# Products in slabs of five tiles, with two blocks of gathered rows held, in a two-layer feature-cross kernel

## What was changed

A slab is now one half of 512 columns of up to five tiles that share a tile of `next_h`; VectorE makes it with two instructions of 5 x 256 columns (layer 1) or one of 3 or 4 x 512 (layer 0). The ring has four slabs, and a slab's low parts are written over its products. The tiles that are multiplied in three passes are chosen anew (9 of 20 and 2 of 7), and the pairs of layer 0 differ a little. Rows and ids have two buffers, and GpSimd begins 8 gathers of the next block before it waits for the landing of the last. The two reduces over dimensions become additions of halves; the odd half of `cur1` is taken out of PSUM by VectorE, which adds it to the even half, and no more by ScalarE. The perceptron runs once for two blocks, with 256 columns. SyncE issues the loads in another order and waits for products made. The core of the diff:

```diff
-RING = 9
-SPLIT = [[1, 3, 4], [2, 7, 9, 12, 14, 16, 18], [2, 4, 7, 9, 12, 14, 16, 18]]
+GROUPS0 = [[(0, 1), (1, 2), (2, 3), (3, 4)], [(0, 2), (1, 3), (2, 4)]]
+GROUPS1 = [[(t, u) for t in range(XT)] for u in range(HT)]
+SPLIT0, SPLIT1 = [2, 0], [2, 2, 3, 2]
+BLOCK = phase(1, 0) + phase(0, 0) + phase(1, 1) + phase(0, 1)
+SLOTS, HIGHS, LAG = 4, 2, 2
...
+        ring_at = -(-nc.sbuf_base // 32) * 32
+        prod = sb("prod", [PART, SLOTS, XT, BANK])
+        low = nc.alloc_sbuf_tensor_at("low", [PART, SLOTS, XT, BANK], fp32r, offset=ring_at)
+        ids_now = sb("ids_now", [PART, 2, FIELDS], u32)
+        emb = sb("emb", [PART, 2, FIELDS * DIM])
...
-            with pool.Fori(2, BLOCKS) as b:
-                pool.wait_ge(gathered, GATH_SEM * (b - 1))
-                load_ids(b)
-                pool.wait_ge(transposed, b - 1)
-                gather(b, lambda f: gathered)
+            for g in range(1, PAIRS):
+                pool.wait_ge(transposed, 2 * g - 1)
+                pool.wait_ge(ids_in[1], 16 * g)
+                gather(1, begun, lambda f: gathered[1])
+                if g < PAIRS - 1:
+                    pool.wait_ge(gathered[0], GATH_SEM * g)
+                    load_ids(2 * g + 2, 0)
+                gather(1, rest, lambda f: gathered[1])
+                if g < PAIRS - 1:
+                    pool.wait_ge(transposed, 2 * g)
+                    pool.wait_ge(ids_in[0], 16 * (g + 1))
+                    gather(0, begun, lambda f: gathered[0])
+                    pool.wait_ge(gathered[1], GATH_SEM * (g + 1))
+                    load_ids(2 * g + 3, 1)
+                    gather(0, rest, lambda f: gathered[0])
...
+            def multiply(slab, i, n, tiles, h=None):
+                if not (isinstance(n, int) and n + i < SLOTS):
+                    dve.wait_ge(used, n + i + 1 - SLOTS)
+                slot, many, at = i % SLOTS, len(slab.group), slab.bank * BANK
+                if h is None:
+                    (t, u), cols = slab.group[0], slice(at, at + BANK)
+                    nc.vector.tensor_tensor(prod[0:K0, slot, 0:many, :], tiles[0:K0, t:t + many, cols],
+                                            tiles[0:K0, u:u + many, cols], ALU.mult).then_inc(made, 1)
+                    return
+                u = slab.group[0][1]
+                for piece in range(0, BANK, PIECE):
+                    cols = slice(at + piece, at + piece + PIECE)
+                    last = nc.vector.tensor_tensor(
+                        prod[:, slot, :, piece:piece + PIECE], tiles[:, :, cols],
+                        h[:, u:u + 1, cols].broadcast_to([PART, XT, PIECE]), ALU.mult)
+                last.then_inc(made, 1)
+
+            def subtract(slabs, i, slot, part, k):
+                slab = slabs[i]
+                tiles = slice(len(slab.group) - slab.split, len(slab.group))
+                rows = K0 if slab.layer == 0 else PART
+                dve.wait_ge(high_made, k + 1)
+                nc.vector.tensor_tensor(low[0:rows, slot, tiles, :], prod[0:rows, slot, tiles, :],
+                                        high[0:rows, part, 0:slab.split, :].bitcast(fp32),
                                         ALU.subtract).then_inc(low_made, 1)
...
+            def halve_direct(b):
+                dve.wait_ge(cur0_ready, 2 * b + 2)
+                nc.vector.tensor_tensor(direct[:, 0:512], direct[:, 0:512], direct[:, 512:1024],
+                                        ALU.add).then_inc(direct_half, 1)
...
-            def sum_cur1(b):
...
-                nc.vector.tensor_reduce(
-                    feat_a[:, :], cur1[:, :, :].rearrange("l p (d b) -> l b (p d)", d=DIMS),
-                    AX.X, ALU.add).then_inc(feat_a_ready, 1)
+            def add_odd(b, end):
+                dve.wait_ge(used, end)
+                dve.wait_ge(cur1_even, b + 1)
+                nc.vector.scalar_tensor_tensor(cur1[:, :], acc1[:, :], 0.0, cur1[:, :],
+                                               ALU.max, ALU.add).then_inc(cur1_both, 1)
+
+            def halve_cur1(b):
+                dve.wait_ge(cur1_both, b + 1)
+                nc.vector.tensor_tensor(cur1[:, 0:512], cur1[:, 0:512], cur1[:, 512:1024],
+                                        ALU.add).then_inc(cur1_half, 1)
...
+            def sum_cur1(b, at, pairs, odd):
+                dve.wait_ge(cur1_quarter, b + 1)
+                if not odd and not fixed(pairs, 0):
+                    dve.wait_ge(m1_done, pairs)
+                nc.vector.tensor_tensor(feat_a[:, at:at + PART], cur1[:, 0:128], cur1[:, 128:256],
+                                        ALU.add).then_inc(feat_a_ready, 1)
```

More of the change, by code:

```diff
@@ L28 @@
 from concourse import mybir
+from collections import namedtuple
 from contextlib import ExitStack
@@ L56 @@
[L56 to L95, removed]
-    else:
[L97 to L100, removed]
@@ new lines, with whole, parted @@
+MOST = 3
+PAIRS0 = [pair for group in GROUPS0 for pair in group]
+def whole(group, n):
+    return group[:len(group) - n]
+def parted(group, n):
+    return group[len(group) - n:]
+WHOLE0 = [pair for g, n in zip(GROUPS0, SPLIT0) for pair in whole(g, n)]
+PARTED0 = [pair for g, n in zip(GROUPS0, SPLIT0) for pair in parted(g, n)]
+WHOLE1 = [pair for g, n in zip(GROUPS1, SPLIT1) for pair in whole(g, n)]
+PARTED1 = [pair for g, n in zip(GROUPS1, SPLIT1) for pair in parted(g, n)]
+Slab = namedtuple("Slab", "layer p bank group split first last")
@@ new lines, in phase @@
+def phase(layer, p):
+    groups, split = (GROUPS0, SPLIT0) if layer == 0 else (GROUPS1, SPLIT1)
+    if layer == 0:
+        order = [(g, bank) for bank in range(2) for g in range(len(groups))]
+    else:
+        order = [(g, bank) for g in range(len(groups)) for bank in range(2)]
+    return [Slab(layer, p, bank, groups[g], split[g], g == 0, g == len(groups) - 1) for g, bank in order]
+PROLOGUE = phase(0, 0) + phase(0, 1)
+BLOCK = phase(1, 0) + phase(0, 0) + phase(1, 1) + phase(0, 1)
+LAST = phase(1, 0) + phase(1, 1)
@@ L115, with splits @@
+N0, N1 = len(phase(0, 0)), len(phase(1, 0))
+N_FIRST, N_BLOCK = len(PROLOGUE), len(BLOCK)
+EVEN, NEXT_0, ODD, NEXT_1 = 0, N1, N1 + N0, 2 * N1 + N0
+SLOTS, HIGHS, LAG = 4, 2, 2
+def splits(slabs):
+    return sum(slab.split > 0 for slab in slabs)
+K_FIRST, K_BLOCK = splits(PROLOGUE), splits(BLOCK)
+assert N_FIRST % SLOTS == N_BLOCK % SLOTS == 0
+assert K_FIRST % HIGHS == K_BLOCK % HIGHS == 0
 TCH = 5
@@ L334, in body @@
-                if more_h and x_is_stored:
-                    load_shift(x_next, 0)
[L336 to L342, removed]
+                made_1, made_2 = value(slab_at(b, NEXT_0)), value(slab_at(b, ODD))
+                made_0, made_3 = value(slab_at(b, 0)), value(slab_at(b, NEXT_1))
@@ new lines, in body @@
+                if first:
+                    store_h(1, 2)
+                    load_x(0, 1)
+                    sp.wait_ge(h_stored[1], 16)
+                    load_h(1)
+                    store_x(X_BLOCK, 1)
+                if more_h:
+                    sp.wait_ge(x_stored, x_stores)
+                    sp.wait_ge(made, made_0)
+                    load_shift(x_next, 0)
+                if not first:
+                    store_h(1, relus_odd)
+                    sp.wait_ge(h_stored[1], stores_odd)
+                    load_h(1)
@@ L351, in body @@
                     store_x(x_after, emb_blocks)
[L352 to L359, removed]
+                if more_h:
+                    sp.wait_ge(made, made_3)
+                    load_x(x_next, 1)
+            body(0, context=(0, 0), first=True)
@@ L361, in _, with gather @@
+            body(1)
+            with sp.Fori(1, PAIRS - 1) as g:
+                body(2 * g, context=(g, sp.snap(g * PAIR)))
+                body(2 * g + 1)
+            body(BLOCKS - 2, more_x=False, context=(PAIRS - 1, BATCH - PAIR))
+            body(BLOCKS - 1, more_x=False, more_h=False)
         @block.gpsimd
         def _(pool):
[L363 to L370, removed]
-                for f in range(FIELDS):
+            def gather(p, fields, rows_in):
+                for f in fields:
@@ L380, in _, with load_ids @@
-            gather(0, lambda f: first_rows[f // 8])
+            def load_ids(b, p):
+                pool.dma_start(ids_now[:, p, :], ids[:, bass.ds(b * FIELDS, FIELDS)]).then_inc(ids_in[p], 16)
+            begun, rest = range(8), range(8, FIELDS)
+            pool.wait_ge(first_ids_in[0], 16)
+            gather(0, range(FIELDS), lambda f: first_rows[f // 8])
+            pool.wait_ge(first_ids_in[1], 16)
+            gather(1, begun, lambda f: gathered[1])
             for c in range(TCH):
@@ L455, in round_high @@
-            def round_high(phase, b, rows=PART, only=None):
-                n, k, slot, part = begins(phase, b)
-                for i, c in enumerate(SPLIT[phase[0]]):
-                    if only is not None and c not in only:
-                        continue
-                    act.wait_ge(made, n + c + 1)
```

(217 more changed lines are left out.)

469 lines of the change are left out of this document (152 added, 317 removed).

## The computation

```python
e = stack([tbl_f[ids[:, f]] for f in range(39)], axis=1)       # [2048, 39, 16]
z0 = einsum('bid,bjd->bdij', e, e).reshape(B, 16, 39 * 39)
cur0 = relu(einsum('bdk,kl->bld', z0, W0))                     # 128 channels
next_h, direct0 = split(cur0, 2, axis=1)                       # 64 and 64
z1 = einsum('bid,bjd->bdij', e, next_h).reshape(B, 16, 39 * 64)
cur1 = relu(einsum('bdk,kl->bld', z1, W1))                     # 128 channels
z = sum(concatenate([direct0, cur1], axis=1), axis=-1)         # over the 16 dimensions
h = concatenate([z, dense_ctx], axis=1)                        # 64 + 128 + 16
h = relu(h @ W_top1 + b_top1); h = relu(h @ W_top2 + b_top2)
y = h @ W_top3
```

## Where the time went without the edit

| what | value |
|---|---|
| median of three runs | 1784.99 us |
| span of the profiled execution (the one that the rows are of) | 1780.5 us |
| TensorE matmul busy | 1506.3 us (85%) |
| VectorE busy | 1445.8 us (81%) |
| ScalarE busy | 498.1 us (28%) |
| GpSimd busy | 1327.6 us (75%) |
| chain that ended last | GpSimd's gathers 71%, issue 11%, TensorE 11%, DMA 4% |
| gathers (L372) | 624 of 2114 ns, 1318.8 us |
| products of layer 1 (L528) | 384 instructions, 729.2 us |
| subtractions (L538) | 336 instructions, 409.3 us |

### One profiled run, no edit

One profiled execution on the slowest core, in us unless ns is written; L12 is line 12 of the kernel. 1 busy time (PEld: TensorE's weight loads), 2 busy tenths in 40 slices (PEclk: granted clock), 3 DMA queues, 4 the chain that ended last, 5 costly groups with the idle time before them and its releaser, 6 DMA issues.

```text
span 1780.5 us, 16823 instructions
## 1 busy us (share of the span) xinstructions
PE 1506.3 (85%) x4784; PEld 873.7 (49%) x4784; DVE 1445.8 (81%) x922; ACT 498.1 (28%) x596; POOL 1327.6 (75%) x643
## 2 busy tenths in 40 slices
PE   0369598997979889797997979799797988979998
PEld 0135354554545545454553545455454554545555
DVE  1377698796979969697996969889696996969995
ACT  0122132232323323232332323223232332323322
POOL 7778788797978979797897978879797897940000
PEclk9979799898989989898998989999898998989998
DMA  3759477674657757476774647776465775646730
GB/s 88 162 130 207 105 170 169 151 163 110 161 141 169 168 134 169 104 160 146 179 168 109 164 105 162 169 167 156 111 160 130 169 168 136 160 110 157 169 83 1
DMA packets 112746, 255.46 MB, mean 143 GB/s; under 512 B 23674, under 2 KB 54266, under 8 KB 112724
## 3 DMA queue, kind: packets, MB, share of 16 engines
q1 hardware_dynamic: 92244, 249.72, 58.5%
q0 software_dynamic: 20448, 5.45, 3.2%
q10 hardware_dynamic: 32, 0.01, 0.0%
HBM read 236.47 MB, written 18.62 MB: 143 GB/s over the span
## 4 chain that ended last, share of the span: by engine, by line
POOL 71%; issue 11%; PE 11%; DMA 4%; POOLq 0%; ACT 0%; DVE 0%
POOL emb L372 71%; PE acc L700 10%; DMA emb<-in_tbl,ids_now 2%; DMA ids_now<-in_ids 2%; PE ps_m L739 0%; PE ps_m L729 0%; DVE feat_a L596 0%; PE ps_m L725 0%; PE ps_m L747 0%; ACT cur L414 0%; POOLq L126 0%; POOLq L386 0%; PE ps_t L673 0%; ACT hid L435 0%; POOLq L378 0%
## 5 line engine op out<-in xcount | busy, mean ns | idle before, releaser
L372 POOL DMA_INDIRECT emb<-in_tbl,ids_now x624 | 1318.8, 2114 | 222.9 <-issue 187.3
L700 PE MATMUL acc<-prod,w_sb 128*128 128x512 f32 (+1 forms) x2112 | 992.4, 609 | 20.5 <-DVE prod L528 13.7
L528 DVE TENSOR_TENSOR prod<-tile_x,tile_h 128x2048 f32<-128x2048 f32 (+1 forms) x384 | 729.2, 1925 | 13.6 <-PE acc L700 11.1
L700 PEld LDWEIGHTS acc<-prod,w_sb 128*128 128x128 f32 (+1 forms) x2112 | 404.8, 194 | 410.3 <-issue 379.3
L465 ACT ACTIVATE high<-prod 128x1024 fp32r<-128x1024 f32 (+1 forms) x336 | 355.5, 1058 | 830.6 <-DVE prod L528 677.7
L538 DVE TENSOR_TENSOR low<-prod,high 128x1024 fp32r<-128x1024 f32 (+1 forms) x336 | 409.3, 1218 | 194.8 <-ACT high L465 193.9
L700 PE MATMUL acc<-high,w_high 128*128 128x512 f32 (+1 forms) x672 | 343.1, 592 | 0.0
L528 DVE TENSOR_TENSOR prod<-shift_x 117x1024 f32<-117x1024 f32 (+1 forms) x127 | 247.9, 1971 | 92.9 <-DMA shift_x<-x_dram 63.1
L673 PE MATMUL ps_t<-ident_sb,emb 128*128 128x128 f32 (+1 forms) x80 | 22.2, 433 | 243.0 <-DMA emb<-in_tbl,ids_now 243.0
L700 PE MATMUL acc<-high,w_low 128*128 128x512 f32 (+1 forms) x672 | 212.4, 398 | 0.0
L700 PE MATMUL acc<-low,w_high 128*128 128x512 f32 (+1 forms) x672 | 209.3, 393 | 3.2 <-DVE low L538 3.2
(11 more groups left out here) (26 smaller groups left out, 208.3 us busy)
## 6 DMA issues: line engine op xcount, KB each, us to landing
tile_x<-x_dram SPq DMA_DIRECT2D x160, 512.0 KB, 7.9
shift_x<-x_dram SPq DMA_DIRECT2D x465, 156.0 KB
tile_h<-h_dram SPq DMA_DIRECT2D x128, 512.0 KB, 11.9
emb<-in_tbl,ids_now POOLq DMA_INDIRECT x624, 2.3
h_dram<-next_h SPq DMA_DIRECT2D x32, 256.0 KB, 4.1
x_dram<-emb_t SPq DMA_DIRECT2D x30, 256.0 KB
tile_x<-x_dram SPq DMA_DIRECT2D x15, 156.0 KB
x_dram<-emb_t SPq DMA_DIRECT2D x32, 56.0 KB
```

The lines of the kernel that those rows point to most:

```text
L372: nc.gpsimd.indirect_dma_start(out=emb[:, f * DIM:(f + 1) * DIM], out_offset=None, in_=tables[f], in_offset=bass.IndirectOffsetOnAxis(ap=i ...
L528: nc.vector.tensor_tensor(prod[0:rows, slot:slot + many, :], a, b, ALU.mult).then_inc(made, many)
L700: last = nc.tensor.matmul(acc[:, cols], stationary, moving[:, cols], start=(c == 0), stop=(c == COUNT[phase[0]] - 1))
```

## On the chip

Change in run time: -9.6%.

The kernel takes 1614.49 us (1609.79 to 1615.59) in place of 1784.49 us in the same sessions: ratio 0.9043, 95% interval 0.9028 to 0.9059, some 170 us less. The span of the profiled execution is 1613.8 us. From its page: busy time by engine, the chain that ended last, and the groups of the gathers and of layer 1's products.

What follows compares the result with a forecast made beforehand. The prediction took GpSimd's gathers to set the old period of 105.8 us a block; at 92 us a block, 14 periods save 193 us, so about 1590 us, range 1535 to 1690.

Steps and rivals of the forecast that it cites:

- What set the period before: GpSimd's embedding gather, not the arithmetic, sets the period: blocks of gathers begin 105.8 us apart while transposes wait for rows.
- What makes it shorter: Next block's gathers begin without drain, load of ids and transposes between blocks, old rows still held: 89 to 95 us.
- The other route: Gathers wait for VectorE's instruction boundaries; products of 1280 elements give more: 77 us for 39, 97 with one 20 us wait.
- The arithmetic's own time: TensorE and VectorE need nearly the same time in the old kernel: 105.8 less 234.7/14, or 89 us a block.
- That arithmetic hardly moves: Slabs keep elements, reduces become adds of some 2.3 us, VectorE takes one eviction: both engines near 89 to 90 us.
- The sum: Over the run, 14 periods of 105.8 less 92 us save 193 us, giving about 1590 us.
- The likeliest case: A block takes 92 us, within 89 to 95, for about 1590 us in all.
- The strongest way to the other side: Many short adds replace reduces and each bring a 20 us gather wait: some 110 us a block, about 1845 us; slower 0.11.

## Review

### Why the prediction was right, and where its steps were not

**The main cause.** The kernel is 170 us faster because GpSimd's gathers left the path that sets the period. With one gather a block in place of 39 the old kernel took 1563.6 us instead of 1785, so they cost it 222 us; with the same cut the new kernel took 1612.4 us instead of 1614.5, so they cost it nothing that its runs can tell. Of the 222 us, some 50 were lost again to waits between TensorE and VectorE: the new kernel with one gather a block fell from 1612.4 to 1562.5 us when the low parts were made one slab earlier, with the same work.

**What set the period before.** The prediction said the gathers, at 105.8 us a block. That was right, as the 222 us show.

**What makes it shorter.** The prediction put first that the next block's gathers begin without the wait for the last rows to land, the load of ids and the transposes between two blocks, since two blocks are held. This was the wrong part of the change. The new kernel with the old serial order of the gathers took 1618.0 us, 3.5 us more, hardly clear of the spread; the old kernel with two blocks held took 1703.5 us, with 100.2 us a block and TensorE still waiting for rows. Holding two blocks thus gives 82 us where gathers are slow and next to nothing where they are quick. The other route, which the prediction had as a caution, is the one that suffices: beside the new arithmetic the gathers pass sooner. The mean gather fell from 2114 to 1592 ns, and one block's 39 took 82.9 us to issue, 14.6 us of it a single held gather; the prediction had 77 us for a block without such a wait and 97 us with one of 20 us. Products in pieces of 5 x 256 columns are one part of this: with slabs in one piece of 5 x 512 the mean was 1995 ns and the time 1655.7 us. They are not enough alone: with the same pieces, but the low parts made one slab earlier and VectorE hardly ever held by a full ring, the mean was 1977 ns and the time 1665.1 us. The shares of the other parts of the new arithmetic (sums by halves, perceptron over two blocks) were not tried one by one; between the old arithmetic with two blocks held (1703.5 us) and the new one with slabs in one piece (1655.7 us) they are 48 us together.

**The arithmetic's own time.** The prediction took 89 us a block for the old arithmetic, from 105.8 less all waits for rows divided by 14. That was 1.6 us short: with one gather a block the old kernel's TensorE was full at 90.57 us a block. Two errors meet in it. All waits had been divided by the blocks of the steady part, those of the first block's rows too (52.0 us of TensorE's waits for rows fell in the first 60 us). In one steady block of the old kernel, from transposes to transposes, TensorE idles for only 12.5 of 106 us and is busy for 93.46 us. But those 93.46 us are more than the work: behind TensorE's wait for rows, which ends at 1053 us, the mean granted clock is 0.78 for 13 us (1.00 is the level of 2.4 GHz, 0.5 that of 1.2):

```profile
1053.00:1159.00 106.00, 93.46 (x299) 54.30 (x299) 90.02 (x56) 31.00 (x37) 89.97 (x40) 0.93 0.64 149
1053.00:1066.00 13.00, 12.83 (x36) 7.18 (x37) 7.43 (x6) 5.11 (x7) 8.84 (x6) 0.78 0.22 54
```

By an estimate from the second line, 13 us at 0.78 lose 2.9 us, and 93.46 less 2.9 comes out at the 90.57 us that the other run measured at a clock of 1.00. So a block's wait for rows cost TensorE some 3 us more than the wait itself.

**That arithmetic hardly moves.** The prediction expected 89 to 90 us of VectorE and of TensorE again, and no term for waits between the two. The work did hardly move: VectorE was busy 192.0 of 200 us in a period of 93.07 us, or 89.3 us a block. But the period is neither engine's work. The sum of busy times left out that a ring of four slabs, with low parts made two slabs late, leaves the engines little room: from 200 to 1400 us VectorE waited 49.6 us for a free slab and TensorE at least 24.5 us for low parts. With low parts one slab earlier and no more than one gather a block, a block took 90.2 us.

**The sum.** The likeliest case was 92 us a block and 1590 us in all; the run gave 93.07 and 1614.5. Over the sum's 14 periods the 1.07 us are 15 us of the gap of 24; the other 9 us lie outside these periods, in the start or the end, and no run splits them. The 92 was reached for another reason than the one measured: it stood for gathers that just fall behind, while the gathers had some 10 us to spare in a block and the two engines set the time. That it came so near is in part luck.

**The strongest way to the other side.** The prediction feared that the short adds each bring a wait of 20 us, and gave 110 us a block for two more such waits; its own terms, 77 us and three waits of 20 us, make 137, less idle time that it didn't size. The adds brought no such waits: with slabs in one piece gathers even passed beside them, in 1.16 us at 710.41 us. But a held gather is a real danger. With the low parts one slab earlier and all gathers, the time was 1665.1 us, since single gathers were held up to 48.11 us when VectorE had hardly a pause. In the changed kernel the longest hold, 14.6 us, ended in one of VectorE's waits for a free slab. So the waits that cost the new kernel 50 us also let its gathers through; the one way tried of taking them away brought the gathers back.

### What to carry to other kernels

When an engine off the arithmetic sets the period, measure the ceiling first: the same kernel with that work cut to a fraction says what all remedies together can give (here 222 us), and the same cut after the change says what is still owed. In these runs a gather issued by GpSimd next to a full VectorE went at the pace of VectorE's instructions, so their lengths and pauses were part of its cost, and a second buffer gave back only 82 of the 222 us. Two engines with nearly equal busy times needed slack in the ring between them: without it the period was some 3 us a block longer than either's work, 50 us in all.

### What the runs showed of the hardware

A gather's issue takes 0.94 us when VectorE is idle, reduces, or adds with one input in PSUM. Beside VectorE's instructions with two inputs in SBUF it mostly ends some 0.9 us behind the start of VectorE's next instruction, and so takes the longer, the longer these are: mostly 1.1 us beside the changed kernel's products of 1280 elements, up to 3.57 us beside a product of 2560. The Trainium skill, in "SBUF — State Buffer", section "Who interferes with whom", states that a VectorE instruction with two SBUF inputs contends with a GpSimd instruction that reads SBUF, and that one with at most one SBUF input, outside VectorE's 2-port modes, does not. The trace agrees, if a gather, whose ids lie in SBUF, counts as one that reads it: 0.95 us beside the addition from PSUM, 3.57 us beside a product of 2560 elements.

A gather can also miss every boundary between VectorE's instructions for a long time: 20 us in most blocks of the old kernel, which the prediction knew, 12 and 14.6 us in most pairs of blocks of the changed one, and 48.11 us with the low parts one slab earlier. The holds of 48.11 and 40.30 us ended where VectorE began an addition with one input in PSUM, and where it paused. So did those of the changed kernel: the gather that began at 661.58 us ended at 676.19 us, 0.8 us after VectorE had run dry at 675.37 us.

```profile
673.62 1.75 DVE L517 TENSOR_TENSOR prod<-shift_x 117x1536 f32<-117x1536 f32 x1
676.31 2.90 DVE L523 TENSOR_TENSOR prod<-tile_x,tile_h 128x1280 f32<-128x1280 f32 x2 [0.95 <-PE acc L716]
```

The 20 us holds of the old kernel ended beside a subtraction, with no pause in the rows. Why some gathers pass at the next boundary and others are held across six and more (34 in the longest hold) is not settled.
